# Output projection of two attention layers in matmuls of 512 columns, with two buffers of turned blocks and an output stored in two halves

## The chip, the cores and the metric

The kernel runs on the 8 cores of one Trainium2 chip. Each core computes one image of the batch of eight, on its own, with the same program; nothing is exchanged. The metric is the device time of the slowest core in microseconds (us), the median of several executions.

## The reference

Two attention layers follow one another on x of shape (8, 512, 32, 32), which is 512 channels by 1024 pixels per image, all in float32. Cut to what matters, for one image:

```python
# layer 0: group norm, then
qkv = qkv_w @ xn + qkv_b                     # 3*512 x 1024, 8 heads of 64 channels
weight = softmax((q * s).T @ (k * s))        # per head 1024 x 1024
h = proj_w @ (weight applied to v) + proj_b  # 512 x 1024
x1 = (x + h) / sqrt(2)
# layer 1: no norm, its own weights
x2 = x1 + proj(softmax(q.T k / 8) v) + b_proj
```

## The kernel before

**What stays where.** `acc` holds the 512 channels as four chunks (c = 0 to 3) of 128 partitions by 1024 pixels; it starts as x and collects the output projection. `xs` holds the layer's input as a rounded part and its remainder (HI, LO), since each projection is made of three products with fp32r operands: HI with HI, HI with LO, LO with HI. The heads are worked in four pairs p.

**A step.** A pair has 8 steps, a layer 32 (`STEPS`). In a step TensorE (PE) makes the scores of 128 rows for both heads of the pair (`scores`, 128x1024 each, three PSUM slots in turn), VectorE (DVE) takes their maximum, ScalarE (ACT) the exponential with its row sum, DVE the reciprocal, GpSimd (POOL) the scaling. A head's 128 rows of one step are a unit u; a step has units 2s and 2s+1.

**Turning.** Two steps make a quarter of the pixels (256 rows, four units). The weighting of v needs the probabilities turned. DVE turns them in 32x32 blocks (`turn`) into one of three buffers `blocks[g % 3]`, g counting the quarters of both layers (16 a layer), and SyncE (SP) then issues 16 transfers (`shuffle`) that bring the blocks to their places in `pt[g % 2]`. The first of the four turns of quarter g waits until the transfers of quarter g - 3 have landed, since they read the same buffer. This wait stands in DVE's order behind the maximum of unit 2s and ahead of that of unit 2s+1. The transfers of g wait until `pt[g % 2]` has been used by quarter g - 2. The last quarter of each layer (units 60 to 63) is turned by PE instead (`turn_unit`, with an identity); its probabilities lie in the buffer `blocks[g % 3]`.

**Weighting and projecting.** `attend` (called pv) makes the 128x256 output of one quarter of a pair in 32 records of matmuls. ACT takes it out of PSUM twice (`keep_o`: `o_hi` rounded, `o_sum` full), POOL makes the remainder `o_lo` (`rest_o`). `project_out` projects it: an item ("proj", p, quarter, part) makes two of the four channel chunks of one quarter in six matmuls of 256 columns, and DVE adds the 128x512 result to `acc` (`add_projection`).

**The order** is written by hand. `schedule` gives each step its small work: behind the scores of the next step PE runs that list in its order. pv of quarter q of pair p is in step 8p + 2q + 5, its two projection items in the two or three steps behind it (8p + 2q + 7 and + 8); from step 7 to step 30 each step has just one. What would fall behind step 30 stands in the lists `END_A`, `END_B`, `END_C`. All this small work (q, k and v projections, pv, proj) takes turns on two PSUM banks (`ps_small0`, `ps_small1`): an item can begin once the item two before it has been taken out (`small_free`). ACT takes an item out in the step behind that in which PE made it, pv behind both exponentials of that step. Adds of the last pair that complete a part of `acc` are followed by a wait for their own end (`own`) before they free the bank.

**Between the layers and at the end** ACT adds the bias and scales (`finish`) half by half; in layer 1 its second half goes as two quarters (`OUTPUT`), quarter 3 first. SP stores each piece.

The matmuls of 512 columns that the prediction compares with are those of `project_qk` (12 an item), those of 256 columns also in `project_v` (24 an item).

## Time and profile before

| | us |
|---|---|
| median of 3 executions | 495.32 (494.28 to 495.69) |
| the profiled execution | 495.4 |
| its span on the slowest core, number 7 | 493.7 |
| spans of the eight cores | 487.8 to 493.7 |
| PE busy on core 7 | 450.3 (91%) |
| DVE busy | 372.1 (75%) |
| ACT busy | 252.4 (51%) |
| POOL busy | 220.9 (45%) |

The span runs from the first to the last instruction of a core. Busy matmul time is a union of overlapping records, so the pace of PE is read from where one matmul starts to where the next does. A row of a timeline gives the start, the length, the engine, the line and, in brackets, how long the engine had been idle and for whom.

### The profile page before, as it was taken

The numbers are of one execution on the slowest core, as the hardware profiler recorded it, in microseconds if no ns is written. First come the engines' busy times: TensorE is split into PE (matmuls) and PEld (weight loads), VectorE is DVE, ScalarE is ACT, GpSimd is POOL, SyncE is SP. The second block draws the span as 40 slices with busy tenths as digits, with TensorE's granted clock in tenths as the row PEclk, the third lists the DMA queues.
The fourth block names the chain that finished last, engine by engine and source line by source line (L and its number), as shares of the span: only waits on it lengthen the run. The fifth ranks groups of instructions, "written<-read, shape, count | busy, mean of one in ns | idle before, by whom it ended". The sixth has DMA issues, their size and how long they took to land. (4 is left out here: it accounts for less than half of the span.)

```text
span 493.7 us, 8504 instructions; the slowest of 8 cores (487.8 to 493.7 us)
## 1 busy us (share of the span) xinstructions
PE 450.3 (91%) x2756; PEld 293.5 (59%) x2756; DVE 372.1 (75%) x496; ACT 252.4 (51%) x437; POOL 220.9 (45%) x211
## 2 busy tenths in 40 slices
PE   0389999999999999988999999999999999988995
PEld 0257767666565565544876766666656566544584
DVE  4675776888888885888765577688888888788842
ACT  1535565555545554544543556555544555354464
POOL 1542454545544552654332445554554554345321
PEclk9999999999999999988999999999999999998899
DMA  8400588997978897888700058779787777477763
GB/s 187 112 1 1 118 192 169 207 211 167 206 176 186 168 212 160 198 182 196 161 2 1 22 145 202 178 177 224 186 201 172 171 185 176 115 176 168 177 172 106
DMA packets 32171, 76.08 MB, mean 154 GB/s; under 512 B 10112, under 2 KB 11136, under 8 KB 32128
## 3 DMA queue, kind: packets, MB, share of 16 engines
q1 hardware_dynamic: 28384, 68.73, 59.1%
q10 hardware_dynamic: 3744, 6.82, 7.6%
q8 instruction: 22, 0.36, 0.3%
q14 instruction: 21, 0.17, 0.1%
HBM read 10.51 MB, written 2.10 MB: 26 GB/s over the span
## 5 line engine op out<-in xcount | busy, mean ns | idle before, releaser
L750 POOL TENSOR_SCALAR probs<-probs,row_inv 128x1024 f32<-128x1024 f32 x120 | 134.7, 1123 | 210.0 <-POOLq L749 108.8
L571 DVE TENSOR_REDUCE neg_max<-ps_scores 128x1 f32<-128x1024 f32 x128 | 155.2, 1213 | 85.1 <-DVEq L570 84.6
L454 ACT ACTIVATE probs<-ps_scores,neg_max 128x1024 f32<-128x1024 f32 x120 | 134.3, 1119 | 137.6 <-ACTq L450 137.1
L587 DVE STREAM_TRANSPOSE probs_blocks<-probs 128x1024 f32<-128x1024 f32 x120 | 146.8, 1223 | 0.0
L344 PE MATMUL ps_scores<-k_heads,q_heads 64*128 64x512 f32 x512 | 132.0, 635 | 14.4 <-ACT probs L454 7.4
L375 PE MATMUL ps_small<-probs_t,v_pixels 128*64 128x256 f32 x1024 | 117.4, 383 | 0.8 <-PEq L284 0.8
L375 PEld LDWEIGHTS ps_small<-probs_t,v_pixels 128*64 128x64 f32 x1024 | 72.8, 137 | 36.1 <-issue 1.6
L344 PEld LDWEIGHTS ps_scores<-k_heads,q_heads 64*128 64x128 f32 x512 | 45.2, 189 | 66.1 <-issue 47.3
L390 PEld LDWEIGHTS ps_small<-o_hi,w_o 128*128 128x128 f32 x256 | 44.6, 193 | 41.9 <-issue 41.9
L390 PE MATMUL ps_small<-o_hi,w_o 128*128 128x256 f32 x256 | 62.9, 310 | 1.2 <-PEq L284 1.1
L312 PE MATMUL ps_small<-xs,w_k 128*128 128x512 f32 x192 | 50.0, 409 | 7.1 <-DVE xs L669 6.0
L597 DVE TENSOR_TENSOR acc<-ps_small,acc 128x512 f32<-128x512 f32 x64 | 42.4, 663 | 12.9 <-DVEq L595 12.7
L326 PEld LDWEIGHTS ps_small<-w_v,xs 128*128 128x128 f32 x384 | 47.0, 191 | 6.2 <-issue 6.1
L326 PE MATMUL ps_small<-w_v,xs 128*128 128x256 f32 x384 | 49.0, 285 | 0.0
L312 PEld LDWEIGHTS ps_small<-xs,w_k 128*128 128x128 f32 x192 | 36.2, 195 | 19.0 <-DVE xs L669 7.4
L312 PE MATMUL ps_small<-xs,w_q 128*128 128x512 f32 x192 | 46.8, 393 | 0.0
L312 PEld LDWEIGHTS ps_small<-xs,w_q 128*128 128x128 f32 x192 | 35.3, 188 | 10.0 <-issue 3.0
L390 PE MATMUL ps_small<-o_lo,w_o 128*128 128x256 f32 x128 | 36.6, 286 | 0.0
L766 POOL TENSOR_TENSOR o_lo<-o_sum,o_hi 128x256 fp32r<-128x256 f32 x32 | 24.0, 749 | 15.2 <-POOLq L765 15.2
L390 PEld LDWEIGHTS ps_small<-o_lo,w_o 128*128 128x128 f32 x128 | 24.9, 195 | 0.0
L454 ACT ACTIVATION_READ_ACCUMULATOR probs<-ps_scores,neg_max 128x1 f32 x120 | 23.3, 194 | 0.0
L576 DVE RECIPROCAL row_inv<-row_sum 128x1 f32<-128x1 f32 x128 | 19.0, 148 | 3.0 <-ACT probs_blocks L454 2.6
(64 smaller groups left out, 236.7 us busy)
## 6 DMA issues: line engine op xcount, KB each, us to landing
probs_t<-probs_blocks SPq DMA_DIRECT2D x480, 128.0 KB, 3.0
w_stage<-w ACTq DMA_DIRECT2D x26, 256.0 KB, 5.0
acc<-x SPq DMA_DIRECT2D x8, 256.0 KB, 6.1
probs_t<-w SPq DMA_DIRECT2D x4, 256.0 KB, 9.0
y<-acc SPq DMA_DIRECT2D x4, 256.0 KB, 2.1
y<-acc SPq DMA_DIRECT2D x8, 128.0 KB, 1.9
w_stage<-w SPq DMA_DIRECT2D x2, 256.0 KB, 5.6
bias<-b SPq DMA_DIRECT2D x1, 12.0 KB, 8.5
```

What stands on the lines that cost most here:

```text
L312: last = nc.tensor.matmul(out[:], wt[kind][:, wl, k, :], xs[:, xl, k, halves[half]], start=n == 0, stop=n == len(terms) - 1)
L326: last = nc.tensor.matmul(out[:, i * 256:(i + 1) * 256], xs[:, xl, k, pixels], wv[:, wl, k, :], start=m == 0, stop=m == len(terms) - 1)
L344: last = nc.tensor.matmul(ps_s[(first + h) % SLOTS][:, halves[half]], qs[rows, p % 2, qb * P:(qb + 1) * P], ks[rows, p % 2, halves[half]], ...
L375: last = nc.tensor.matmul(out[h * D:(h + 1) * D, 0:256], vst[:, p, c, h * D:(h + 1) * D], pt[quarter % 2][:, :, c, h, :].rearrange("p a (b ...
L390: last = nc.tensor.matmul(out[:, i * 256:(i + 1) * 256], wo[p % 2][:, wl, 2 * part + i, :], o[:, quarter % 2, :], start=n == 0, stop=n == 2)
L454: nc.scalar.activation(probs_of(layer, u), ps_s[n % SLOTS][:], ACT.Exp, bias=neg_max[:, u % 2:u % 2 + 1], accum_out=row_sum[:, u % 2:u % 2 ...
L571: nc.vector.tensor_reduce(neg_max[:, u % 2:u % 2 + 1], ps_s[(2 * layer * STEPS + u) % SLOTS][:], AX_X, ALU.max, negate=True).then_inc(max_ ...
L576: nc.vector.reciprocal(row_inv[:, u % 8:u % 8 + 1], row_sum[:, u % 2:u % 2 + 1]).then_inc(inv_ready, 1)
L587: done = nc.vector.transpose(blocks[g % 3][:, :, :, u % 2, u // 2 % 2, :].rearrange("p t c i -> p c t i"), probs_of(layer, u).rearrange("p ...
L597: add = nc.vector.tensor_tensor(at, ps_m[n][:].rearrange("p (c q) -> p c q", c=2), at, ALU.add)
L750: nc.gpsimd.tensor_scalar(probs_of(layer, u), probs_of(layer, u), row_inv[:, u % 8:u % 8 + 1], 1.0, ALU.mult, ALU.mult).then_inc(probs_rea ...
L766: nc.gpsimd.tensor_tensor(o_lo[:, quarter % 2, :], o_sum[:, quarter % 2, :], o_hi[:, quarter % 2, :].bitcast(F32), ALU.subtract).then_inc( ...
```

## The change

Three things are changed.

1. A projection item is now ("proj", p, half, c): one channel chunk of a half of the pixels (two quarters), in three matmuls of 512 columns. The first item of a half waits for both quarters (`o_split` twice). `o_hi` and `o_lo` hold four quarters in place of two. The four items of half 0 are in steps 8p + 9 to 8p + 12, those of half 1 in 8p + 13 to 8p + 16, so that from step 9 to step 30 each step has one. Two items a layer leave steps 7 and 8; `END_A` has two more, ("proj", 2, 1, 2) and ("proj", 2, 1, 3). `END_A` ends with the four items of half 0 of the last pair, `END_C` holds the four of half 1.
2. There are two buffers of turned blocks, `blocks[g % 2]`; the first turn of quarter g waits for the landing of quarter g - 2. The probabilities of units 60 to 62 lie in `probs`, those of unit 63 in the part of `k_heads` that is free by then.
3. `finish` and the stores of layer 1 go by two halves, so 8 stores of 256 KB in place of 4 of 256 KB and 8 of 128 KB.

The core of the diff:

```diff
@@ schedule
-            step = 8 * p + 2 * quarter + 5
-            for part in range(2):
-                if step + 2 + part < STEPS - 1:
-                    items[step + 2 + part].append(("proj", p, quarter, part))
+            step = 8 * p + 2 * (quarter // 2 * 2) + 7
+            for c in (2 * (quarter % 2), 2 * (quarter % 2) + 1):
+                if step + 2 + c < STEPS - 1:
+                    items[step + 2 + c].append(("proj", p, quarter // 2, c))
...
-END_A = [("pv", 3, 1), ("turn", 60), ("proj", 3, 0, 0), ("turn", 61), ("proj", 3, 0, 1), ("turn", 62), ("turn", 63),
-         ("proj", 3, 1, 0), ("proj", 3, 1, 1)]
+END_A = ([("pv", 3, 1), ("turn", 60), ("proj", 2, 1, 2), ("turn", 61), ("proj", 2, 1, 3), ("turn", 62), ("turn", 63)]
+         + [("proj", 3, 0, c) for c in range(4)])
 END_B = [("pv", 3, 3), ("pv", 3, 2)]
-END_C = [("proj", 3, 3, 0), ("proj", 3, 3, 1), ("proj", 3, 2, 0), ("proj", 3, 2, 1)]
+END_C = [("proj", 3, 1, c) for c in range(4)]
...
@@ project_out
-                if part == 0:
-                    pe.wait_ge(o_split, 1).then_inc(o_split, -1)
+                if c == 0:
+                    pe.wait_ge(o_split, 2).then_inc(o_split, -2)
                 out = start_small(layer, key)
-                for i in range(2):
-                    for n, (wl, o) in enumerate(((HI, o_hi), (HI, o_lo), (LO, o_hi))):
-                        last = nc.tensor.matmul(out[:, i * 256:(i + 1) * 256], wo[p % 2][:, wl, 2 * part + i, :], o[:, quarter % 2, :], start=n == 0, stop=n == 2)
+                for n, (wl, o) in enumerate(((HI, o_hi), (HI, o_lo), (LO, o_hi))):
+                    last = nc.tensor.matmul(out[:], wo[p % 2][:, wl, c, :], o[:, 2 * half:2 * half + 2, :].rearrange("p q i -> p (q i)"), start=n == 0, stop=n == 2)
...
@@ turn
-                if u % 4 == 0 and g > 2:
-
-                    dve.wait_ge(landed[(g - 3) % 2], landings(g - 3))
+                if u % 4 == 0 and g > 1:
+
+                    dve.wait_ge(landed[g % 2], landings(g - 2))
...
@@ add_projection
-                at = acc[:, 2 * part:2 * part + 2, quarter_cols(quarter)]
-                add = nc.vector.tensor_tensor(at, ps_m[n][:].rearrange("p (c q) -> p c q", c=2), at, ALU.add)
-                if p == PAIRS - 1 and quarter in ((1, 2, 3) if layer + 1 == LAYERS else (1, 2)):
+                at = acc[:, c, halves[half]]
+                add = nc.vector.tensor_tensor(at, ps_m[n][:], at, ALU.add)
+                if p == PAIRS - 1:
                     own(add)
                     dve.sem_inc(small_free[n], 1)
-                    dve.sem_inc(acc_done, 2)
+                    dve.sem_inc(acc_done, 1)
```

The first place is PE's order in steps 6 to 8 of layer 0 (the piece begins with the pv of step 5 and ends with the scores of step 10). Before:

```order
L375 MATMUL ps_small<-probs_t,v_pixels 64x256 x16
L344 MATMUL ps_scores<-k_heads,q_heads 128x512 x4
L326 MATMUL ps_small<-w_v,xs 128x256 x24
L344 MATMUL ps_scores<-k_heads,q_heads 128x512 x4
L390 MATMUL ps_small<-o_hi,w_o 128x256
L390 MATMUL ps_small<-o_lo,w_o 128x256
L390 MATMUL ps_small<-o_hi,w_o 128x256 x2
L390 MATMUL ps_small<-o_lo,w_o 128x256
L390 MATMUL ps_small<-o_hi,w_o 128x256
L375 MATMUL ps_small<-probs_t,v_pixels 64x256 x16
L344 MATMUL ps_scores<-k_heads,q_heads 128x512 x4
L390 MATMUL ps_small<-o_hi,w_o 128x256
```

And now:

```order
L370 MATMUL ps_small<-probs_t,v_pixels 64x256 x16
L339 MATMUL ps_scores<-k_heads,q_heads 128x512 x4
L321 MATMUL ps_small<-w_v,xs 128x256 x24
L339 MATMUL ps_scores<-k_heads,q_heads 128x512 x4
L370 MATMUL ps_small<-probs_t,v_pixels 64x256 x16
L339 MATMUL ps_scores<-k_heads,q_heads 128x512 x4
L321 MATMUL ps_small<-w_v,xs 128x256 x24
L339 MATMUL ps_scores<-k_heads,q_heads 128x512 x4
L384 MATMUL ps_small<-o_hi,w_o 128x512
L384 MATMUL ps_small<-o_lo,w_o 128x512
L384 MATMUL ps_small<-o_hi,w_o 128x512
```

The projection items of steps 7 and 8 are gone from there; the first stands in step 9.

The second place is PE's order at the end of layer 0, from the last turned units (`turn` 62 and 63) to the two pv of `END_B`. Before, two items stand between them:

```order
L360 MATMUL ps_scores<-ident,probs_blocks 128x128 x16
L390 MATMUL ps_small<-o_hi,w_o 128x256
L390 MATMUL ps_small<-o_lo,w_o 128x256
L390 MATMUL ps_small<-o_hi,w_o 128x256 x2
L390 MATMUL ps_small<-o_lo,w_o 128x256
L390 MATMUL ps_small<-o_hi,w_o 128x256 x2
L390 MATMUL ps_small<-o_lo,w_o 128x256
L390 MATMUL ps_small<-o_hi,w_o 128x256 x2
L390 MATMUL ps_small<-o_lo,w_o 128x256
L390 MATMUL ps_small<-o_hi,w_o 128x256
L375 MATMUL ps_small<-probs_t,v_pixels 64x256 x32
```

And now four:

```order
L355 MATMUL ps_scores<-ident,k_heads 128x128 x8
L384 MATMUL ps_small<-o_hi,w_o 128x512
L384 MATMUL ps_small<-o_lo,w_o 128x512
L384 MATMUL ps_small<-o_hi,w_o 128x512 x2
L384 MATMUL ps_small<-o_lo,w_o 128x512
L384 MATMUL ps_small<-o_hi,w_o 128x512 x2
L384 MATMUL ps_small<-o_lo,w_o 128x512
L384 MATMUL ps_small<-o_hi,w_o 128x512 x2
L384 MATMUL ps_small<-o_lo,w_o 128x512
L384 MATMUL ps_small<-o_hi,w_o 128x512
L370 MATMUL ps_small<-probs_t,v_pixels 64x256 x32
```

Behind the two pv four items follow in both kernels; the first of them projected the output of the first pv alone, and now projects that of both.

The third place is DVE's order in layer 0 around the first turn of quarter 4 (step 9), with the numbers of the buffers. Before:

```order
L571 TENSOR_REDUCE neg_max<-ps_scores2 128x1
L576 RECIPROCAL row_inv<-row_sum 128x1
L587 STREAM_TRANSPOSE probs_blocks0<-probs0 128x8x4x32
L571 TENSOR_REDUCE neg_max<-ps_scores0 128x1
L576 RECIPROCAL row_inv<-row_sum 128x1
L587 STREAM_TRANSPOSE probs_blocks1<-probs1 128x8x4x32
L597 TENSOR_TENSOR acc<-ps_small1,acc 128x2x256
L571 TENSOR_REDUCE neg_max<-ps_scores1 128x1
```

And now:

```order
L561 TENSOR_REDUCE neg_max<-ps_scores2 128x1
L566 RECIPROCAL row_inv<-row_sum 128x1
L577 STREAM_TRANSPOSE probs_blocks1<-probs0 128x8x4x32
L561 TENSOR_REDUCE neg_max<-ps_scores0 128x1
L566 RECIPROCAL row_inv<-row_sum 128x1
L577 STREAM_TRANSPOSE probs_blocks0<-probs1 128x8x4x32
L561 TENSOR_REDUCE neg_max<-ps_scores1 128x1
```

The turn of quarter 4 goes into buffer 0 in place of 1, the one that quarter 2 had, and the add behind it is gone from this step.

## Rows read from the trace of the kernel before

**Rows 1.** The page: busy us, share of the span, instructions.

```profile
PE 450.3 (91%) x2756; PEld 293.5 (59%) x2756; DVE 372.1 (75%) x496; ACT 252.4 (51%) x437; POOL 220.9 (45%) x211
```

**Rows 2.** Timeline of PE, layer 0, step 8: start, us, engine, line, count.

```profile
94.89 0.39 PE L390 MATMUL ps_small<-o_hi,w_o 128*128 128x256 f32 x1
95.11 0.28 PE L390 MATMUL ps_small<-o_lo,w_o 128*128 128x256 f32 x1
...
95.70 3.03 PE L326 MATMUL ps_small<-w_v,xs 128*128 128x256 f32 x24
```

**Rows 3.** Timelines, layer 0: exponential of step 27, then scores of step 28.

```profile
210.25 1.12 ACT L454 ACTIVATE probs<-ps_scores,neg_max 128x1024 f32<-128x1024 f32 x1 [1.58 <-ACTq L450]
...
211.51 3.66 PE L344 MATMUL ps_scores<-k_heads,q_heads 64*128 64x512 f32 x8 [1.85 <-ACT probs L454]
```

**Rows 4.** Windows view: us, busy of PE, PEld, DVE, ACT, POOL, PEclk, DMA.

```profile
211.00:216.00 5.00, 4.49 (x14) 1.95 (x14) 3.94 (x6) 2.19 (x5) 2.33 (x3) 0.66 0.92 203
```

**Rows 5.** Timeline of PE, layer 0, projections of step 22, scores of 24.

```profile
181.80 2.91 PE L312 MATMUL ps_small<-xs,w_k 128*128 128x512 f32 x12
184.55 2.88 PE L312 MATMUL ps_small<-xs,w_q 128*128 128x512 f32 x12
188.34 1.99 PE L344 MATMUL ps_scores<-k_heads,q_heads 64*128 64x512 f32 x8 [0.91 <-issue]
```

**Rows 6.** Transfers of layer 0's quarters 2, 9, layer 1's 3: issues, landing.

```profile
L265 SPq DMA_DIRECT2D probs_t<-probs_blocks x16: 507/580/1328, 81.8 to 92.9; - x16
DMA to landing us min/median/max: 2.5/4.5/5.7
...
L265 SPq DMA_DIRECT2D probs_t<-probs_blocks x16: 507/576/1163, 168.2 to 178.3; - x16
DMA to landing us min/median/max: 2.3/5.4/6.7
...
L265 SPq DMA_DIRECT2D probs_t<-probs_blocks x16: 507/576/1720, 325.8 to 336.7; - x16
DMA to landing us min/median/max: 2.3/3.8/4.1
```

**Rows 7.** Timeline of DVE: first turns of quarters 4, 11, layer 1's 5.

```profile
96.31 1.23 DVE L587 STREAM_TRANSPOSE probs_blocks<-probs 128x1024 f32<-128x1024 f32 x1
...
100.79 1.22 DVE L571 TENSOR_REDUCE neg_max<-ps_scores 128x1 f32<-128x1024 f32 x1 [0.34 <-DVEq L570]
...
182.41 1.23 DVE L587 STREAM_TRANSPOSE probs_blocks<-probs 128x1024 f32<-128x1024 f32 x1
...
340.14 1.23 DVE L587 STREAM_TRANSPOSE probs_blocks<-probs 128x1024 f32<-128x1024 f32 x1
```

**Rows 8.** Timeline of PE, layer 0: scores of step 11, k of step 10.

```profile
105.09 1.99 PE L344 MATMUL ps_scores<-k_heads,q_heads 64*128 64x512 f32 x8
...
107.82 2.90 PE L312 MATMUL ps_small<-xs,w_k 128*128 128x512 f32 x12
```

**Rows 9.** Timeline of ACT, layer 0: pv of step 9, q of step 22.

```profile
106.16 0.47 ACT L479 ACTIVATE o_hi<-ps_small,bias 128x256 fp32r<-128x256 f32 x1
...
187.55 0.69 ACT L462 ACTIVATE q_heads<-ps_small,bias 128x512 f32<-128x512 f32 x1 [0.88 <-ACTq L461]
```

**Rows 10.** Timeline of PE at the end of layer 0.

```profile
243.71 0.36 PE L390 MATMUL ps_small<-o_hi,w_o 128*128 128x256 f32 x1
...
245.81 7.13 PE L375 MATMUL ps_small<-probs_t,v_pixels 128*64 128x256 f32 x64 [0.42 <-PEq L284]
252.86 0.39 PE L390 MATMUL ps_small<-o_hi,w_o 128*128 128x256 f32 x1
...
255.36 0.36 PE L390 MATMUL ps_small<-o_hi,w_o 128*128 128x256 f32 x1 [0.19 <-PEq L284]
...
257.45 3.00 PE L312 MATMUL ps_small<-xs,w_k 128*128 128x512 f32 x12 [0.34 <-PEq L284]
```

**Rows 11.** Timeline of DVE, end of layer 0: last add before the two pv.

```profile
245.95 0.69 DVE L597 TENSOR_TENSOR acc<-ps_small,acc 128x512 f32<-128x512 f32 x1 [0.44 <-DVEq L595]
```

More of the change, by code:

```diff
@@ L110, in build @@
         probs = [sb(f"probs{i}", [P, T]) for i in range(3)]
-        blocks = [sb(f"probs_blocks{i}", [P, 4, NB // 4, 2, 2, QUAD]) for i in range(3)]
+        blocks = [sb(f"probs_blocks{i}", [P, 4, NB // 4, 2, 2, QUAD]) for i in range(2)]
         pt = [sb(f"probs_t{i}", [P, 4, NC8, 2, 2 * QUAD]) for i in range(2)]
         o_sum = sb("o_sum", [P, 2, 256])
-        o_hi = sb("o_hi", [P, 2, 256], F32R)
+        o_hi = sb("o_hi", [P, 4, 256], F32R)
         ident = sb("ident", [P, P])
-        o_lo = sb("o_lo", [P, 2, 256], F32R)
+        o_lo = sb("o_lo", [P, 4, 256], F32R)
         averager = sb("averager", [P, P])
@@ L177, in build @@
         halves = [slice(0, HALF), slice(HALF, T)]
-        OUTPUT = [halves[0], slice(3 * 256, T), slice(HALF, 3 * 256)]
         FIRST_W = [("k", 0), ("q", 0), ("v", 0), ("v", 1)]
@@ L270, in _ @@
                     shuffle(layer * QUARTERS + n)
-            for pixels in OUTPUT:
+            for pixels in halves:
                 for c in range(KC):
@@ L359, in turn_unit @@
                     for c in range(4 * half, 4 * half + 4):
-                        last = nc.tensor.transpose(turned_slot(layer, u)[:, c * P:(c + 1) * P], probs_of(layer, u)[:, c * P:(c + 1) * P], ident[:])
+                        last = nc.tensor.transpose(turned_slot(layer, u)[:, c * P:(c + 1) * P], probs_of(u)[:, c * P:(c + 1) * P], ident[:])
                     last.then_inc(to_dve if half else to_act, 1)
@@ L379, in project_out @@
             def project_out(layer, key):
[L381 to L382 removed]
+                _, p, half, c = key
+                if (half, c) == (0, 0):
                     pe.wait_ge(w_ready["o"], 1).then_inc(w_ready["o"], -1)
[L385 to L386 removed]
+                if c == 0:
+                    pe.wait_ge(o_split, 2).then_inc(o_split, -2)
                 out = start_small(layer, key)
[L388 to L390 removed]
+                for n, (wl, o) in enumerate(((HI, o_hi), (HI, o_lo), (LO, o_hi))):
+                    last = nc.tensor.matmul(out[:], wo[p % 2][:, wl, c, :], o[:, 2 * half:2 * half + 2, :].rearrange("p q i -> p (q i)"), start=n == 0, stop=n == 2)
                 last.then_inc(to_dve, 1)
@@ L450, in exps @@
                 act.wait_ge(max_ready, 1).then_inc(max_ready, -1)
-                if u >= 4 * SHUFFLED and u % 4 == 0:
-                    free = layer * QUARTERS + u // 4 - 3
-                    act.wait_ge(landed[free % 2], landings(free))
-                nc.scalar.activation(probs_of(layer, u), ps_s[n % SLOTS][:], ACT.Exp, bias=neg_max[:, u % 2:u % 2 + 1],
+                nc.scalar.activation(probs_of(u), ps_s[n % SLOTS][:], ACT.Exp, bias=neg_max[:, u % 2:u % 2 + 1],
                                      accum_out=row_sum[:, u % 2:u % 2 + 1]).then_inc(exp_done, 1)
@@ L478, in keep_o @@
                 act.sem_inc(pt_used, 1)
-                nc.scalar.activation(o_hi[:, quarter % 2, :], ps_m[n][:, 0:256], ACT.Identity, bias=bias_at(layer, p, 2))
+                nc.scalar.activation(o_hi[:, quarter, :], ps_m[n][:, 0:256], ACT.Identity, bias=bias_at(layer, p, 2))
                 own(nc.scalar.activation(o_sum[:, quarter % 2, :], ps_m[n][:, 0:256], ACT.Identity, bias=bias_at(layer, p, 2)))
@@ L553, in _ @@
                     take(layer, key)
-                for pixels in (halves[1:] if layer + 1 < LAYERS else OUTPUT[1:]):
-                    for c in range(KC):
-                        finish(layer, pixels, c)
+                for c in range(KC):
+                    finish(layer, halves[1], c)
                 if layer + 1 < LAYERS:
```

21 lines of the change are left out of this document (8 added, 13 removed).

## The prediction

> **What bounds the kernel now.** I read the page first: TensorE (PE) is busy 91% of the span, VectorE (DVE) 75% [rows 1]. A busy share is no bound by itself, so I went through PE's timeline step by step. From step 0 to 26 of both layers one small item starts where the one before it ends: in step 8 the six matmuls of a projection item start at 94.89 and the v projection at 95.70, with no idle time in a row between [rows 2]. The exceptions are scores that wait some 0.9 us for q or k of their own pair, as those of step 24 [rows 5]. PE sets the pace there, and what is taken from or put on PE in these steps counts in full, as long as nobody is late for it. In steps 26 to 30 this is different. Twice a layer (four times in all) the small work is one projection item alone, and the scores wait for an exponential: those of step 28 for 1.85 us [rows 3]. After such a wait the granted clock of core 7 was 0.66 in the mean over 211 to 216 us, so a part ran at 1.2 GHz [rows 4], and the scores show 3.66 us for the 1.99 that they take in other steps [rows 3, 5]: a wait can cost some 1.7 us on top of itself. A second kind of stretch not bound by columns is the end of a layer, where the order of a few items and their takers decides. So three questions matter: what an item costs on PE, who is late for PE in the loop, and how the end of a layer runs.
>
> **Part 1: three matmuls of 512 columns for six of 256.** The columns stay the same. An item took 95.70 - 94.89 = 0.81 us; the second matmul starts 0.22 behind the first, so the other five take 0.118 each [rows 2]. For 512 columns the nearest row is k of step 22: twelve in 184.55 - 181.80 = 2.75, so 0.229 each [rows 5]. The first of an item behind the scores keeps its extra 0.10. The new item is 3 x 0.229 + 0.10 = 0.79, a gain of 0.02 for each of the 44 items in the loops: -0.9 us. The bounds are 0, and 0.12 x 44 = 5.3 should the extra 0.10 vanish. The weight loads that are saved lie beside other matmuls at either size, or 0.229 would not be so near to twice 0.118. The Trainium skill (TensorE: Matmul & The Clock Gate, Back-to-back issue gap) puts the sustained pace at 512 columns at about 131 ns. An estimate by that figure would be an item of 3 x 0.131 + 0.10 = 0.49, and 14 us gained in 44 items; here the trace disagrees with its 0.229, and this is weighed as a rival below.
>
> **Part 2: two items leave steps 7 and 8 and come back at the end.** In the loop that is -0.81 x 2 = -1.6 us a layer, if the steps stay bound by PE. DVE also has two adds less there, and those of the moved items come later.
>
> **Part 3: two buffers.** The first turn of a quarter now waits for the transfers of the quarter two before. It stands on DVE ahead of the maximum of the second unit, the other turns, the add, and so ahead of the exponentials, of what ACT takes out behind them, and of the next scores. Was there room? I set the landing against the turn. Quarter 2 of layer 0 was issued until 92.9 and took up to 5.7 more: landed by 98.6 [rows 6]. The first turn of quarter 4 was at 96.31 [rows 7], and would now be at 95.5 with the item of step 7 gone. The transfers don't move with it, since they begin when pv of quarter 0 has been taken out, before step 7. So DVE waits 3.1 us. From that turn to the maximum of unit 20 DVE had 100.79 - 96.31 - 0.34 idle = 4.14 of work [rows 7], less an add of 0.6 that is gone: the maximum starts at 102.15. Its exponential starts 1.35 later (the maximum's 1.22 and about 0.1), and the scores of step 11 start 211.51 - 210.25 = 1.26 behind an exponential they wait for [rows 3]: at 104.75. Without a wait they would start at 105.09 - 1.62 = 103.47 [rows 8], so PE loses 1.3. Next, k of step 10 needs the bank of pv of step 9, which ACT takes out behind the exponentials. ACT took it at 106.16 [rows 9] and does so 1.36 later now, at 107.5; two operations of 0.47 and a hand-over, some 1.1, make 108.6. PE would be there at 107.82 - 1.62 + 1.3 = 107.5 [rows 8]: another 1.1. Together 2.4 lost where 1.6 was gained: +0.8 us.
>
> Quarter 9 of layer 0: issued until 178.3, up to 6.7 to landing, 185.0 [rows 6]; first turn of quarter 11 at 182.41 [rows 7]: 2.6 us of waiting. Behind it stand the maximum and exponential of unit 47 and then, on ACT, the taking of q of step 22, for which the scores of step 24 wait already 0.91 [rows 5]. ACT was idle 0.88 before it, and with 0.1 more of overlap the rest, 1.6 us, reaches PE [rows 9]: +1.6.
>
> Layer 1, quarter 3: issued until 336.7, up to 4.1 more, 340.8 [rows 6], and 0.6 earlier with step 7's add gone: 340.2. The first turn of quarter 5 was at 340.14 [rows 7], now 338.5: 1.7 of waiting, of which the idle time of DVE and the spare time of the bank leave some 0.8. I take 0.8 between the ends 0 and 1.7, so layer 1's loop is -1.6 + 0.8 = -0.8. In the other quarters (28 wait in all) the same comparison left from none to 5 us of room, or a wait below 1 us that DVE's idle time of 0.3 to 1.1 a step takes up.
>
> The Trainium skill advises to double-buffer so that transfers and work overlap (Trainium Kernel Development and Optimization, Best Practices). An estimate by that rule has part 3 at nothing, 4.8 us below my sum; the rows above disagree in three of the places where I looked, since transposing, 11 us of issuing and a landing of up to 6.7 fill nearly all of the 24 us that two quarters take.
>
> **Part 4: the end of a layer.** Before, two items follow the turned units at 243.71, and pv starts at 245.81 after 0.42 of waiting for its bank [rows 10]. Now there are four items in a row. Each add of them is followed by a wait for its own end, 0.69 + 0.44 = 1.13 us from one to the next [rows 11]. With two banks the third item starts at 245.81 as pv did, its add at 247.08, and pv at 248.08 (an add's start plus 0.99): +2.27.
>
> Then the two pv, 252.86 - 245.81 = 7.05, as before. Behind them the first item now needs the output of both. Before, the item that needed the second pv started at 255.36, which is 2.5 us behind the end of the pv [rows 10]: two operations on ACT, one on POOL, the hand-overs. The 2.5 were covered by two items that had only waited for the first pv. That cover is gone: +2.5. Of the four items behind, the first two used to be held up by that same wait and are not now: from the first item to the next k it was 257.45 - 252.86 = 4.59 [rows 10]; now DVE's adds set it, 1.13 to the first add, 2 x 1.13 to the third, 0.99 to k: 4.38, so -0.2. The end costs 2.27 + 2.5 - 0.2 = +4.6 us, two items included, that is 3.0 net. The end of layer 1 has the same order and reads the same to 0.02: +4.6 for its last add. Bounds for each: 2.3, if the handing over of the second pv is somehow hidden, and 6.5 with a drop of the clock.
>
> **Part 5: finish and stores.** The last finish is one operation of 512 columns for two of 256, its store twice as large. I take 0, within 0.3 either way.
>
> **Part 6: the clock.** The two waits of 2.5 us and the three in the loops are new chances for what rows 3 and 4 show. Four waits of 1.85 cost core 7 that price each time, most other cores never. I take one more on the slowest core, +1.6; ends 0 and 5.
>
> **Sum.** -0.9 + 0.8 + 1.6 - 0.8 + 4.6 + 4.6 + 0 + 1.6 = +11.5, on the profiled execution's own 495.4 us (its span 493.7 and 1.7 around it), which is 0.1 above the median. Forecast 506.8.
>
> **Rivals.**
> (a) *The transfers are never late.* The time to landing varies, with medians of 3.8 to 5.4 us in the three quarters [rows 6]; if it is 2 to 3 us shorter in these places, part 3 costs nothing and part 6 hardly: 506.8 - 4.8 - 1.6 = 500.4, with the ends of the layers left. Against it: the room was already negative with three buffers.
> (b) *The waits feed each other.* A late turn makes the next transfers late and so the turns two quarters on. If 12 more of the 28 waiting quarters lose 0.5 us each, 512.8. Against it: DVE has idle time in each step.
> (c) *Faster.* A matmul of 512 columns costs hardly more than one of 256, since the loading of weights sets the pace in the items. Then an item halves, 0.40 x 44 = 17.6 us gained in the loops where part 1 has 0.9: 490.1. It decides the sign from a pace of 0.14 us on (0.81 - 0.26 = 0.55 for an item; 44 x 0.26 = 11.5 us and part 1). Against it: 0.229 for 512 columns [rows 5].
> (d) *No change.* The end is hidden: a wait moved from one place to another on PE, because the next layer's first k waited for its input anyway. It started 0.34 behind a bank, not behind `xs` [rows 10]; and layer 1 has nothing behind its end. With (a): about 496.
>
> **How the numbers follow.** The forecast (502.5 to 510) has 0.50, (a) 0.22, (b) and worse clocks 0.15, (c) 0.05, (d) 0.04; the remaining 0.04 are stretches between (a) and (d). The range leaves out (c), (d) and the worse half of (b): 499.5 to 513. A measurement of this kernel can tell about 0.3% from no change. Faster by more 0.06, within 0.05, slower 0.89.
>
> **What would show it.** In the profile after: k and q rows unchanged, projection rows at about 0.23 from start to start (part 1; 0.14 would be (c)). On PE in step 10 a wait of about 1.3 before the scores of step 11 and 1.1 before k; before the scores of step 24 an idle time of 2.5 for 0.91 (part 3; none is (a)). On PE at each layer's end two waits in the four items ahead of pv, then 2.5 us idle ahead of the projection behind pv (part 4). Cores with more stretches of granted clock below 1 (part 6). I am wrong if pv or the scores themselves change their length, or if DVE's turns get slower because two buffers lie closer together.

## The result and the profile after

| us | before | after |
|---|---|---|
| median of the slowest core, 4 executions each | 495.5 (494.3 to 497.3) | 506.15 (505.1 to 506.8) |
| the profiled execution | 495.4 | 506.24 |
| its span on the slowest core | 493.7 (core 7) | 504.5 (core 1) |
| mean of its eight spans | 490.1 | 501.2 |

The changed kernel takes 1.021 times as long (1.018 to 1.024): slower, though the interval leaves open whether by 2% or a little less. That is 0.65 us below the forecast of 506.8 and inside the range. The total hides terms that were off and almost cancel, so the rows count for more than the sum. Of the executions used below, one of experiment 1's 12 and one of the kernel before, in which the cores of one die ran at a lower clock, are left out.

The page and the grouped lines of after, slowest core: busy us, share, instructions; then the turns and the first and third matmuls of the projection items, with their busy time and mean ns, and the idle time before them.

```profile
PE 450.2 (89%) x2564; PEld 277.8 (55%) x2564; DVE 372.8 (74%) x496; ACT 252.7 (50%) x433; POOL 220.6 (44%) x211
...
L577 DVE STREAM_TRANSPOSE probs_blocks<-probs 128x1024 f32<-128x1024 f32 x120 | 146.9, 1224 | 7.1 <-DMA probs_t<-probs_blocks 6.9
L384 PE MATMUL ps_small<-o_hi,w_o 128*128 128x512 f32 x128 | 56.7, 448 | 7.4 <-PEq L279 7.4
```

The same two groups before:

```profile
L587 DVE STREAM_TRANSPOSE probs_blocks<-probs 128x1024 f32<-128x1024 f32 x120 | 146.8, 1223 | 0.0
...
L390 PE MATMUL ps_small<-o_hi,w_o 128*128 128x256 f32 x256 | 62.9, 310 | 1.2 <-PEq L284 1.1
```

PE is as busy as before [rows 1] in a span that is 10.8 longer: the change added waiting, not work. On DVE, turns now wait 6.9 us for transfers, where none waited. On PE, projection items wait 7.4 us for a bank or an operand, where they waited 1.2.

To see where it stands I divided PE's timeline at the starts of the scores. "Slowest" is core 1 after less core 7 before; "mean" is the difference of the means over eight cores.

| stretch | predicted | slowest | mean |
|---|---|---|---|
| start and steps 0 to 8, both layers | 0 | +0.2 | +0.2 |
| layer 0, steps 8 to 14 (parts 2, 3) | +0.8 | 0.0 | -0.4 |
| steps 14 to 23, both layers (part 1) | -0.4 | -0.3 | -0.3 |
| layer 0, step 23 to 24 (part 3) | +1.6 | +4.0 | +1.8 |
| layer 0, steps 24 to 31 (part 6, rest of part 1) | +1.1 in both layers | -1.8 | +1.0 |
| end of layer 0 (part 4) | +4.6 | +4.4 | +4.2 |
| layer 1, steps 8 to 14 (parts 2, 3) | -0.8 | -0.2 | -0.8 |
| layer 1, steps 24 to 31 | (in the +1.1) | 0.0 | +0.9 |
| end of layer 1 (part 4) | +4.6 | +4.6 | +4.5 |
| sum | +11.5 | +10.9 | +11.1 |

The last column compares one execution with one. The profiled execution of the kernel before was a good one: the mean of its eight spans is 490.1, and 491.2 over all executions. For after it is 501.2 and 500.6. So the mean core loses 9.4 us rather than 11.1.

**Step 9 to 11, layer 0.** DVE's turn and PE behind it, against [rows 7, 8].

```profile
98.08 1.25 DVE L577 STREAM_TRANSPOSE probs_blocks<-probs 128x1024 f32<-128x1024 f32 x1 [2.41 <-DMA probs_t<-probs_blocks]
```

```profile
104.13 1.99 PE L339 MATMUL ps_scores<-k_heads,q_heads 64*128 64x512 f32 x8 [0.41 <-ACT probs L445]
...
107.98 2.29 PE L307 MATMUL ps_small<-xs,w_k 128*128 128x512 f32 x9 [0.97 <-PEq L279]
```

The turn waits 2.41, the scores 0.41 and k 0.97: 1.4 where two items of 0.8 are gone. The transfers had landed by 98.1 here, when the turn starts, not 98.6.

**Steps 22 to 24, layer 0,** against [rows 5, 6, 7]. PE first, then DVE, then the transfers of quarter 9 (issues from 168.3 to 178.6, landing at most 6.3 later) and the window between the two scores (in the window's row 0.87 is PEclk, behind the busy times of the five engines; the other numbers stand as in [rows 4], and the last is GB/s).

```profile
179.09 1.99 PE L339 MATMUL ps_scores<-k_heads,q_heads 64*128 64x512 f32 x8
181.01 0.50 PE L384 MATMUL ps_small<-o_hi,w_o 128*128 128x512 f32 x1
181.35 0.40 PE L384 MATMUL ps_small<-o_lo,w_o 128*128 128x512 f32 x1
181.58 0.39 PE L384 MATMUL ps_small<-o_hi,w_o 128*128 128x512 f32 x1
181.81 2.89 PE L307 MATMUL ps_small<-xs,w_k 128*128 128x512 f32 x12
186.88 4.58 PE L307 MATMUL ps_small<-xs,w_q 128*128 128x512 f32 x12 [2.18 <-PEq L279]
192.38 1.56 PE L339 MATMUL ps_scores<-k_heads,q_heads 64*128 64x512 f32 x6 [0.91 <-issue]
```

```profile
184.92 1.24 DVE L577 STREAM_TRANSPOSE probs_blocks<-probs 128x1024 f32<-128x1024 f32 x1 [2.40 <-DMA probs_t<-probs_blocks]
186.09 0.65 DVE L587 TENSOR_TENSOR acc<-ps_small,acc 128x512 f32<-128x512 f32 x1
186.66 1.21 DVE L561 TENSOR_REDUCE neg_max<-ps_scores 128x1 f32<-128x1024 f32 x1
```

```profile
L260 SPq DMA_DIRECT2D probs_t<-probs_blocks x16: 507/577/1257, 168.3 to 178.6; - x16
...
DMA to landing us min/median/max: 2.3/4.7/6.3
```

```profile
179.10:192.40 13.30, 10.21 (x39) 6.85 (x37) 6.51 (x8) 5.70 (x10) 4.06 (x4) 0.87 1.01 216
```

178.6 + 6.3 = 184.9, and there the turn starts, after 2.40 of waiting (2.6 predicted). Behind it stands the add of step 22's projection item, to 186.74, and q starts at 186.88: items take turns on two banks, so q (the second behind the item) needs the bank that this add frees. PE idles 2.18 before q. Then q takes 4.58 for the 2.88 of [rows 5], with a granted clock of 0.87 in the stretch. The scores of step 24 wait 0.91 as before.

**The end of layer 0** on PE, against [rows 10].

```profile
245.89 0.48 PE L384 MATMUL ps_small<-o_hi,w_o 128*128 128x512 f32 x1
...
247.97 0.47 PE L384 MATMUL ps_small<-o_hi,w_o 128*128 128x512 f32 x1 [0.44 <-PEq L279]
...
249.10 0.47 PE L384 MATMUL ps_small<-o_hi,w_o 128*128 128x512 f32 x1 [0.20 <-PEq L279]
...
250.24 7.13 PE L370 MATMUL ps_small<-probs_t,v_pixels 128*64 128x256 f32 x64 [0.22 <-PEq L279]
...
259.79 0.47 PE L384 MATMUL ps_small<-o_hi,w_o 128*128 128x512 f32 x1 [2.42 <-PEq L279]
...
261.86 0.47 PE L384 MATMUL ps_small<-o_hi,w_o 128*128 128x512 f32 x1 [0.45 <-PEq L279]
...
264.13 2.98 PE L307 MATMUL ps_small<-xs,w_k 128*128 128x512 f32 x12 [0.20 <-PEq L279]
```

The two waits among the four items ahead of pv, 2.42 of idle time behind it, and 264.13 - 259.79 = 4.34 from the first item behind it to the next k.

**The clock.** Two windows of core 1: as in [rows 4], a mean of 0.66 over 5 us.

```profile
227.00:232.00 5.00, 5.00 (x21) 2.00 (x19) 5.00 (x8) 2.42 (x4) 2.54 (x3) 0.66 0.95 245
449.00:454.00 5.00, 4.53 (x13) 1.61 (x15) 4.03 (x6) 2.15 (x5) 2.29 (x3) 0.66 0.73 169
```

In the profiled executions, the eight cores together had 10 such stretches at 1.2 GHz before, four each on cores 4 and 7, one each on cores 1 and 3, none on the other four. After there are 29, two to five on each core. In the loops each costs some 1.6 us: steps 24 to 31 take 40.67 without one and 42.2 to 42.6 with one. At the end of layer 1 it is less: 34.0 and 34.3 without one, 34.6 to 35.0 with one. The contrast of 10 to 29 is larger than usual: the granted clock, a mean over the eight cores, was 0.995 in that one execution before and 0.992 over all of them, and 0.986 after in both.

### The profile page after: what moved, and what is told of

Same layout as the page of the kernel before. It is cut to its first block and busy times, and to the rows that moved or that the text cites. A ratio compares the mean times of both kernels' runs of the same rounds, so it can differ in the third digit from the quotient of the medians.

```text
span 504.5 us, 8107 instructions; the slowest of 8 cores (496.2 to 504.5 us)
## 1 busy us (share of the span) xinstructions
PE 450.2 (89%) x2564; PEld 277.8 (55%) x2564; DVE 372.8 (74%) x496; ACT 252.7 (50%) x433; POOL 220.6 (44%) x211
## 5 line engine op out<-in xcount | busy, mean ns | idle before, releaser
L740 POOL TENSOR_SCALAR probs<-probs,row_inv 128x1024 f32<-128x1024 f32 x126 | 141.6, 1124 | 221.6 <-POOLq L739 118.4
L445 ACT ACTIVATE probs<-ps_scores,neg_max 128x1024 f32<-128x1024 f32 x126 | 141.1, 1120 | 149.3 <-ACTq L444 148.7
L339 PE MATMUL ps_scores<-k_heads,q_heads 64*128 64x512 f32 x512 | 130.2, 627 | 15.0 <-ACT probs L445 7.8
L384 PE MATMUL ps_small<-o_hi,w_o 128*128 128x512 f32 x128 | 56.7, 448 | 7.4 <-PEq L279 7.4
L384 PEld LDWEIGHTS ps_small<-o_hi,w_o 128*128 128x128 f32 x128 | 24.5, 191 | 50.1 <-issue 47.0
L307 PE MATMUL ps_small<-xs,w_q 128*128 128x512 f32 x192 | 48.4, 402 | 2.2 <-PEq L279 2.2
L307 PEld LDWEIGHTS ps_small<-xs,w_q 128*128 128x128 f32 x192 | 36.9, 194 | 13.4 <-issue 5.6
L384 PE MATMUL ps_small<-o_lo,w_o 128*128 128x512 f32 x64 | 25.8, 403 | 0.0
L445 ACT ACTIVATION_READ_ACCUMULATOR probs<-ps_scores,neg_max 128x1 f32 x126 | 24.4, 193 | 0.0
L470 ACT ACTIVATE o_hi<-ps_small,bias 128x256 fp32r<-128x256 f32 x32 | 15.0, 469 | 13.1 <-ACTq L468 13.1
```

Of the source, the lines that this page charges most:

```text
L307: last = nc.tensor.matmul(out[:], wt[kind][:, wl, k, :], xs[:, xl, k, halves[half]], start=n == 0, stop=n == len(terms) - 1)
L339: last = nc.tensor.matmul(ps_s[(first + h) % SLOTS][:, halves[half]], qs[rows, p % 2, qb * P:(qb + 1) * P], ks[rows, p % 2, halves[half]], ...
L384: last = nc.tensor.matmul(out[:], wo[p % 2][:, wl, c, :], o[:, 2 * half:2 * half + 2, :].rearrange("p q i -> p (q i)"), start=n == 0, stop ...
L445: nc.scalar.activation(probs_of(u), ps_s[n % SLOTS][:], ACT.Exp, bias=neg_max[:, u % 2:u % 2 + 1], accum_out=row_sum[:, u % 2:u % 2 + 1]). ...
L740: nc.gpsimd.tensor_scalar(probs_of(u), probs_of(u), row_inv[:, u % 8:u % 8 + 1], 1.0, ALU.mult, ALU.mult).then_inc(probs_ready, 1)
```

## The experiments

All are compared with runs of the kernel before on the same chip. The median is that of the slowest core; since stretches of low clock fall on one core or another, I also give the mean over all cores and executions of a kernel, which is steadier (standard error 0.1 to 0.4): 491.2 before, 500.6 after.

**1. Two buffers alone,** on the kernel before. The probabilities of units 60 to 63 lie as in the changed kernel.

```diff
-        blocks = [sb(f"probs_blocks{i}", [P, 4, NB // 4, 2, 2, QUAD]) for i in range(3)]
+        blocks = [sb(f"probs_blocks{i}", [P, 4, NB // 4, 2, 2, QUAD]) for i in range(2)]
...
-                if u % 4 == 0 and g > 2:
-                    dve.wait_ge(landed[(g - 3) % 2], landings(g - 3))
+                if u % 4 == 0 and g > 1:
+                    dve.wait_ge(landed[g % 2], landings(g - 2))
```

> The kernel before with the two buffers of turned blocks alone (part 3); projection items, lists and output as before. My theory: the first turn of a quarter waits for late landings, mostly in step 9 and 11 and in step 23 of layer 0, where in the changed kernel steps 22 and 23 together took 4.0 us longer; some in layer 1; I expect +4 to +8 us on 495.5, so 500 to 503.5. Rival: the landings were late only because the change moves items out of steps 7 and 8, or they are covered: within 1.5 us of 495.5.

Measured: 496.06 against 495.98, ratio 1.0007 (0.999 to 1.002); mean over cores +0.4, with a standard error of 0.3. A miss. The waits are there. On core 0, turns in the grouped lines, then q of step 22 in PE's timeline:

```profile
L581 DVE STREAM_TRANSPOSE probs_blocks<-probs 128x1024 f32<-128x1024 f32 x120 | 146.9, 1224 | 6.4 <-DMA probs_t<-probs_blocks 6.4
```

```profile
188.53 2.98 PE L309 MATMUL ps_small<-xs,w_q 128*128 128x512 f32 x12 [2.32 <-PEq L281]
```

So the mechanism of step 22 needs only the two buffers. But step 23 to 24 grows by 2.6 and 1.9 on two cores and by 0.1 or less on four, 0.75 in the mean; layer 0's steps 8 to 14 grow by 0.3 in the mean, layer 1's by 0.1. Core 0 lost 3.8 us by such waits, had one stretch of low clock and came to 494.1. Before, cores 4 and 7 came to 493.7 with no such wait and four stretches of low clock. So the slowest core was slow already, for another reason, and waits on others need hardly lift it. That is not the whole: the mean over cores has no such mask and moved by 0.4 only, though the losses in this one trace are 1.2 in the mean. Why the other executions lost less is not known.

**2. Three buffers in the changed kernel.** To make room `o_lo` is left out: its product reads `o_hi`, in the same three matmuls, so the output has the product with `o_hi` twice in place of the remainder's and is wrong, and layer 1 works on other data; POOL writes its difference back into `o_sum`.

```diff
-                for n, (wl, o) in enumerate(((HI, o_hi), (HI, o_lo), (LO, o_hi))):
+                for n, (wl, o) in enumerate(((HI, o_hi), (HI, o_hi), (LO, o_hi))):
...
-                if u % 4 == 0 and g > 1:
-                    dve.wait_ge(landed[g % 2], landings(g - 2))
+                if u % 4 == 0 and g > 2:
+                    dve.wait_ge(landed[(g - 3) % 2], landings(g - 3))
```

> The changed kernel with three buffers again and everything else kept. To make room, the remainder of the output is formed in place in o_sum and the product with it reads o_hi in its place, so the output is not the reference's; number, size and order of all instructions stay. My theory: the waits in the loops (about 0.1 + 4.0 + 1.4 us over what the moved items give) and some clock go: 506.2 - 5 to 8 = 498 to 501; no wait of a turn for a transfer. Rival (the ends of the layers hold the whole loss, the clock the rest): 505 to 507.

Measured: 500.26, ratio 1.0105 (1.007 to 1.014); mean 497.1.

```profile
L576 DVE STREAM_TRANSPOSE probs_blocks<-probs 128x1024 f32<-128x1024 f32 x120 | 146.9, 1224 | 0.0
```

No turn waits. Steps 8 to 14 take 34.44 on every core in both layers, 1.66 less than before, and step 23 to 24 takes 9.26 on all. So the missing third buffer costs the changed kernel 1.0% or 5 us by the two ratios and 3.5 in the mean over cores, where alone (experiment 1) it costs 0.4. (That the other data of layer 1 leave the time alone is not shown; steps 14 to 23 take 56.25 in both.) The two parts of the change are not independent. In the traces, steps 8 to 14 account for 2.1 of the mean cost after (1.3 + 0.8) and for 0.4 in experiment 1: as I read it, with two items gone the turns come up to 1.66 earlier against transfers that begin as before. Why step 23 to 24 costs 1.8 in the one and 0.75 in the other is not settled; 0.4 of it are two low clocks after.

**3. The last half by quarters.** In the changed kernel, the four items behind the two pv are again those of 256 columns, quarter 3 first.

```diff
-END_C = [("proj", 3, 1, c) for c in range(4)]
+END_C = [("projq", 3, 3, 0), ("projq", 3, 3, 1), ("projq", 3, 2, 0), ("projq", 3, 2, 1)]
```

> The changed kernel with the four items behind the two pv of each layer's end projected by quarters again (quarter 3 first, then 2, two chunks an item, 256 columns), and all else kept. My theory: the two items of quarter 3 cover again what the second pv needs on ScalarE and GpSimd: the idle time of 2.5 us behind the pv goes, the four items take 4.6 in place of 4.3 us, so -2.3 us a layer: 501 to 502.5. Rival (VectorE's adds or the next layer's input set the end anyway): 505.5 to 506.5, with the wait in another place. One in three that a clock drop more or less shifts either by 1.6.

Measured: 501.22, ratio 1.0099 (1.008 to 1.012); mean 495.8. PE behind the pv:

```profile
250.90 7.13 PE L370 MATMUL ps_small<-probs_t,v_pixels 128*64 128x256 f32 x64 [0.19 <-PEq L279]
257.96 0.39 PE L395 MATMUL ps_small<-o_hi,w_o 128*128 128x256 f32 x1
...
259.32 0.36 PE L395 MATMUL ps_small<-o_hi,w_o 128*128 128x256 f32 x1 [0.39 <-PEq L279]
...
260.46 0.35 PE L395 MATMUL ps_small<-o_hi,w_o 128*128 128x256 f32 x1 [0.19 <-PEq L279]
```

The first item starts right where the pv ends, the wait of 2.4 is gone, and the stretch from the last scores of layer 0 to the next layer's is 2.2 shorter (38.79 to 36.56 on most cores). The end of layer 1 is 1.7 shorter in the mean. That is the second half of part 4 on its own. The measured ratio is 1.1% below that of the changed kernel, 5.4 us (4.8 in the mean over cores), more than 2.2 + 1.7. In the means of the two traces the rest lies outside the edited ends: 1.1 less in step 23 to 24 of layer 0, where the transfers were less late, and 0.9 less in steps 24 to 31 of both layers, with 17 stretches of low clock in all for 29; steps 8 to 14 take 1.0 more. The steps of layer 0 run before any edited item, so the difference there is one of executions.

**4. Six matmuls of 256 columns** for the three of 512, all else as changed.

```diff
-                    last = nc.tensor.matmul(out[:], wo[p % 2][:, wl, c, :], o[:, 2 * half:2 * half + 2, :].rearrange("p q i -> p (q i)"), start=n == 0, stop=n == 2)
+                        last = nc.tensor.matmul(out[:, i * 256:(i + 1) * 256], wo[p % 2][:, wl, c, :], o[:, 2 * half + i, :], start=n == 0, stop=n == 2)
```

> The changed kernel with each projection item made in six matmuls of 256 columns (one for each quarter) in place of three of 512. My theory: 0.02 us an item, +0.9 us in all: 506.5 to 507.5. Rival (loading of weights sets the pace): +0.2 us or more for each of the 44 items in the loops, 515 or more. Second rival: nothing at all, 506.2.

Measured: 503.85, ratio 1.0157 (1.014 to 1.018); mean 499.4. The nine items of steps 14 to 23 go from 56.25 back to 56.40, 0.017 each, as expected; the total is 2.3 below the changed kernel instead of a little above it. In this trace there are 25 stretches of low clock for 29 and step 23 to 24 took 10.3 for 11.1 in the mean. Why the slightly longer items go with less of both stays open: four executions are few, and no run here separates the two. What the run does exclude is that matmuls of 512 columns saved anything beyond 0.02 an item.

**5. The add ahead of the first turn,** all else as changed.

```diff
                     if step:
                         inverse(layer, 2 * step - 1)
-                        turn(layer, 2 * step - 2)
                     for key in projections:
                         add_projection(layer, key)
+                    if step:
+                        turn(layer, 2 * step - 2)
```

> The changed kernel with VectorE's add of the projection ahead of the first turn of a step in place of behind it. Theory: in step 23 of layer 0 the add of step 22's item stood behind the waiting turn and held the PSUM bank of q, which is why TensorE lost 4.0 us there and not the 1.6 that I had predicted; with the add ahead of the turn 2.2 us of that and the drop of the clock behind it (1.7) go: 502 to 504.5. Rival: the maximum of the second unit is what matters, which the add doesn't move: 506, and the same 4 us in step 23.

Measured: 503.76, ratio 1.017 (1.014 to 1.020); mean 498.5, 2.0 below the changed kernel. Step 23 to 24 is 9.24 on six cores and 9.45 and 10.08 on the other two. On the six that shows nothing of the order, since their transfers had landed when the turn came. The two others (3 and 5) had a late landing. Core 5, DVE and PE:

```profile
183.21 0.67 DVE L587 TENSOR_TENSOR acc<-ps_small,acc 128x512 f32<-128x512 f32 x1
185.60 1.25 DVE L577 STREAM_TRANSPOSE probs_blocks<-probs 128x1024 f32<-128x1024 f32 x1 [1.72 <-DMA probs_t<-probs_blocks]
```

```profile
185.32 2.88 PE L307 MATMUL ps_small<-xs,w_q 128*128 128x512 f32 x12
189.95 1.99 PE L339 MATMUL ps_scores<-k_heads,q_heads 64*128 64x512 f32 x8 [1.75 <-issue]
```

The turn waits 1.72, q starts without a wait all the same, and the scores behind it lose 0.84 (1.75 for 0.91). The cores of the changed kernel and of the two experiments with the add first (this one and experiment 8) give the rule. The loss is what step 23 to 24 takes beyond 9.26 (turn first) or 9.24 (add first).

| order on DVE | wait of the turn | loss of PE |
|---|---|---|
| turn first (after) | 0.35, 0.88, 1.18, 1.18, 1.21, 1.43 | 0.36, 0.89, 1.21, 1.23, 1.25, 1.44 |
| turn first, with a low clock (after) | 2.40, 2.58 | 4.02, 4.19 |
| add first (experiments 5 and 8) | 1.08, 1.72, 1.78, 2.26, 2.47, 3.26 | 0.21, 0.84, 0.91, 1.39, 1.61, 2.40 |

With the turn first PE loses the whole wait; with the add first it loses the wait less 0.87. This shows the add as what carried DVE's wait to PE. How much of the 2.0 us in the mean is the order stays open: in after all eight cores had a late landing here, and in this trace two, in part because the turn now comes 0.6 later, behind the add.

**6. Four weight loads left out.** To see whether transfers land late because of the weight loads, four loads that ACT issues in steps 19 to 22 of layer 0 are not made: v of pairs 0 and 1, k and q of pair 0 for layer 1, which then computes with old weights.

```diff
+LEFT_OUT = (11, 12, 13, 14)
...
-            for kind, g in found:
+            for kind, g in found if n not in LEFT_OUT else []:
```

> The changed kernel with four loads of weights in each layer's second half left out (the last two v, k and q of the next layer in layer 0 among them; stale weights are rounded in their place, so layer 1's input projections are wrong). Theory: the transfers of quarter 9 land up to 6.7 us after their issue because the loads of steps 19 to 22 share the 16 DMA engines with them; without the loads they land within 3 us as layer 1's do, and steps 22 and 23 take 9.3 us from scores to scores on every core: -2 to -4 us on the slowest, 502 to 504. Rival (the lateness is that of the shuffle itself, which is as long without loads): steps 22 and 23 still take up to 13 us, 506.

Measured: 503.82, ratio 1.0145 (1.011 to 1.018); mean 499.1. Transfers of quarter 9 on core 0:

```profile
L261 SPq DMA_DIRECT2D probs_t<-probs_blocks x16: 507/591/1420, 169.4 to 179.6; - x16
...
DMA to landing us min/median/max: 2.2/2.4/3.4
```

They land at most 3.4 after their issue for 6.3 (3.4 to 3.8 on the eight cores, for 5.2 to 6.6 in after), and step 23 to 24 takes 9.26 on all cores. The slowest core, 4, lost elsewhere: a turn of layer 1's step 9 waited for transfers that needed up to 8.5, next to loads of layer 1 that are still made, and scores behind it waited.

```profile
335.33 1.25 DVE L579 STREAM_TRANSPOSE probs_blocks<-probs 128x1024 f32<-128x1024 f32 x1 [5.09 <-DMA probs_t<-probs_blocks]
```

```profile
341.39 1.99 PE L340 MATMUL ps_scores<-k_heads,q_heads 64*128 64x512 f32 x8 [2.32 <-ACT probs L446]
```

So the weight loads are what makes quarter 9 late. The Trainium skill (DMA: Bandwidth & Descriptors, Issuing engines are not separate DMA queues) says that transfers issued by SyncE and by ScalarE run on the same engines and interleave; the two landings, 6.3 and 3.4, agree.

**7. The kernel before with two items a layer one step later,** so that steps 26 and 28 have two of them and steps 25 and 27 none. This is aimed at the wait of [rows 3], which the change leaves in place.

```diff
+LATER = ((2, 1), (2, 2))
...
-                if step + 2 + part < STEPS - 1:
-                    items[step + 2 + part].append(("proj", p, quarter, part))
+                at = step + 2 + (1 if (p, quarter) in LATER else part)
+                if at < STEPS - 1:
+                    items[at].append(("proj", p, quarter, part))
```

> The kernel before with two items a layer put one step later: (2, 1, 0) from step 25 to 26 and (2, 2, 0) from 27 to 28, the steps in which TensorE waits 1.85 us for an exponential. Theory: these 0.8 us an item are covered there, four times, and the waits that are left, 1.0 us, make the clock drop less often: -3.2 us and up to -3 more on the slowest core, 490 to 493. Rival: two adds in a row on VectorE delay the second maximum and the wait only grows: 495 to 496.

Measured: **491.15, ratio 0.9904 (0.988 to 0.993)**; mean 487.7. It beats both kernels, as expected (490 to 493). PE on core 4:

```profile
211.38 1.99 PE L346 MATMUL ps_scores<-k_heads,q_heads 64*128 64x512 f32 x8 [1.13 <-ACT probs L456]
...
222.25 1.99 PE L346 MATMUL ps_scores<-k_heads,q_heads 64*128 64x512 f32 x8 [0.85 <-ACT probs L456]
...
233.92 2.40 PE L377 MATMUL ps_small<-probs_t,v_pixels 128*64 128x256 f32 x10 [2.34 <-PEq L286]
```

The scores of step 28 wait 1.13 for 1.85 and take 1.99 for the 3.66 of [rows 3]. Steps 24 to 31 take 39.56 and 39.25 on every core, where before they took 40.76 to 44.04, and no core has a stretch of low clock in them. Part of it is given back: pv of quarter 13 now waits for its transfers (2.34 here), and the stretch behind step 31 grows by 0.9 in layer 0 and 0.6 in layer 1, in the mean. How the gain splits between the waits and the clock is read from the traces only: 4 stretches of low clock for 10, and a granted clock of 0.997 for 0.992 over all executions.

**8. Experiments 3 and 5 together.**

> The changed kernel with two things undone or mended at once, the items behind the two pv by quarters (as e3_end_by_quarters) and the add ahead of the first turn (as e5_add_before_turn). If the two losses are separate, their gains add: 506.2 - 4.9 - 2.4 = 498.9, range 497.5 to 500.5. Rival (both only shift which core is slowest): 500.5 to 502.

Measured: 500.64, ratio 1.01 (1.008 to 1.012); mean 495.6, as with experiment 3 alone (495.8). The time is what the rival had. The add first gave 2.0 in the mean alone and nothing here. One reason can be seen in this trace: the turn of quarter 11 waited 1.8 to 3.3 on four cores, and 0.3 to 2.0 on five in experiment 3. On core 0:

```profile
188.53 1.25 DVE L590 STREAM_TRANSPOSE probs_blocks<-probs 128x1024 f32<-128x1024 f32 x1 [3.26 <-DMA probs_t<-probs_blocks]
```

```profile
192.90 3.33 PE L339 MATMUL ps_scores<-k_heads,q_heads 64*128 64x512 f32 x8 [3.31 <-issue]
```

Here the add is out of the way and the wait goes the way of the prediction: turn, maximum, exponential, then the taking of q on ACT. The scores lose 2.40 (3.31 for 0.91) of a wait of 3.26. Which of the two ways carries the wait depends on the order on DVE, not on how late the transfers are: see the table of experiment 5. Why they were later in this execution is not known.

**9. Experiments 2 and 3 together.**

> The changed kernel with three buffers (as e2_three_buffers, with the remainder's product left out in the same way) and the items behind the two pv by quarters. What is left of the change is the width of the matmuls in the loops, the two moved items a layer and the four items ahead of the two pv. Theory: 500.3 - 4.8 = 495.5, range 494 to 497, so the loss is then accounted for. Rival (something in the width or in the buffers' places costs more): 498 or more.

Measured: 497.73, ratio 1.0045 (1.003 to 1.006); mean 494.2, 0.7 above the range that theory gave and still short of the rival's. What is left over the kernel before: the four items ahead of the two pv, in both layers. Steps 24 to 31 of layer 1 were 44.2 to 44.3 on six cores (two stretches of low clock each) where before they were 40.75 on six; this is more than the expectation had. Nor do the two gains add: alone they were 3.5 (experiment 2) and 4.8 (experiment 3) in the mean, together 6.4. What brings the low clocks is open.

**10. Experiment 7 with the add first.**

> The kernel before with the two items a layer put one step later (as e7_before_later_items) and VectorE's adds ahead of the first turn of a step. Theory: the 0.3 us that TensorE waits for a bank behind pv of step 27, and part of the 0.5 to 0.9 ahead of the scores behind it, go; the clock as in e7: 490 to 491, 0 to 1 us below e7. Rival: the adds delay the turns and by that the transfers for which the last pv waits, so 491 to 492.

Measured: 491.57, ratio 0.9934 (0.991 to 0.996); mean 488.2. No gain over experiment 7, and above the 490 to 491 of the theory. Steps 24 to 31 take 39.57 and 39.25, as there; the wait for a bank behind the pv of step 27 (0.35 and 0.36) and the 0.85 ahead of the scores behind it stay. With three buffers, as before, no turn waits that the add could be moved ahead of.

## Why the prediction came out as it did

**Part 1** (0.02 us an item) held: the items' matmuls start 0.23 apart in after (181.35, 181.58, 181.81), and experiment 4 puts the gain at 0.017. **Rival (c)** is false.

**Part 2** (-1.6 a layer) held: -1.66 in experiment 2.

**Part 3, steps 8 to 14.** Right mechanism, sizes too high by 0.8 in layer 0: the scores of step 11 lost 0.4, not 1.3, mainly since the transfers had landed 0.6 earlier than in the trace before. What DVE did from the turn on came out as worked out, and k lost 0.97 for 1.1. Layer 1 predicted -0.8, measured -0.2 on the slowest core and -0.8 in the mean. The comparison of the other quarters was too kind: the first turn of layer 0's quarter 5 waited 0.6 to 1.5 on six cores, and that of layer 1's quarter 4 0.3 to 2.5 on seven.

**Part 3, quarter 9: the step that failed.** "Behind it stand the maximum and exponential of unit 47 and then, on ACT, the taking of q of step 22", with 0.88 of idle time to absorb a part, +1.6. I had followed the wait through ACT alone, although the start of part 3 lists the add behind the turn. The add holds the bank that q of this step needs, so q itself started late, with no idle time to absorb it: PE lost the whole 2.40, where 2.6 less 0.98 was forecast, and the drop of the clock, 1.6, fell into q as well: +4.0 on the slowest core. The table of experiment 5 shows both ways; with the add first the forecast's subtraction is right (0.87). In the mean over cores it was +1.8, as the landing differs from core to core and from one execution to the next.

**Part 4** held in each term. From the first of the four items (245.89) to pv it is 4.35, where 248.08 - 243.71 = 4.37 was worked out. Behind pv PE idles 2.42 for 2.5, and from there to k it is 4.34 for 4.38. Experiment 3 takes the wait of 2.42 back. The 2.27 of the four items ahead of the pv is read from the trace alone; no experiment moves them back. **Rival (d)** is false.

**Part 5** shows in no term: the end of layer 1 came to +4.56, all of it part 4.

**Part 6: wrong on the slowest core.** I took one more stretch of low clock there, +1.6. Both slowest cores have four, so the term is nothing: the stretch in step 23 to 24 is a part of the +4.0, and steps 24 to 31 of layer 0 have one instead of two (-1.8). What changed is the number of cores that have them, 10 stretches to 29 in all in the profiled executions. Of the 19 more, 12 lie in steps 23 to 31 and add 12 x 1.6 / 8 = 2.4 to the mean core; the seven at the ends of the layers cost less each. On the slowest core, which had its four before, they add hardly anything. What brings them is not shown: there are 27 without any turn that waits (experiment 2) and 17 with the end by quarters (experiment 3).

**The sum is close partly by luck.** On the slowest core quarter 9 cost 0.8 more than forecast without its clock and layer 1's steps 8 to 14 cost 0.6 more; layer 0's steps 8 to 14 cost 0.8 less and the clock 1.6 less.

**Rival (a)** (500.4, no transfer late) did not come, though experiment 2, which removes the lateness, gives 500.26. **Rival (b)** did not come: steps 14 to 23 take 56.25 to 56.27 on every core in both layers, so no wait passed on into them.

That two buffers cost 4.8 us (the sum of part 3) whatever else is changed was my reading of them as an addend. Experiments 1 and 2 show an interaction: 0.4 alone, 3.5 in the mean with the items moved. The Trainium skill (Trainium Kernel Development and Optimization, Best Practices) advises to double-buffer for overlap; measured, two buffers were nearly enough in the kernel before, and 1.0% short in the changed one.

## What to carry to other kernels

When a wait is added to an engine, list every instruction behind it and, for each, the PSUM bank or buffer that it frees; the shortest way to the bounding engine carries the wait, and an add can be shorter than the exponential. Put instructions that free a bank ahead of those that wait for a transfer (here worth 2.0 us in the mean over cores in experiment 5, and nothing in experiments 8 and 10). A projection that needs two results to start has no cover for the hand-over of the second: keep the last ones of a layer in small pieces, as in experiment 3. Look at short waits of the bounding engine for what they do to the clock behind them; experiment 7 gained 4.8 us (3.5 in the mean over cores) by moving four items, with the same work.

## What the runs showed of the hardware that was not expected

- A time that is the slowest of eight cores takes up losses on other cores for nothing: with two buffers alone core 0 lost 3.8 us in two places and came to 494.1, where four stretches of low clock had brought others to 493.7 before. The mean over cores shows small effects more steadily.
- The time from issue to landing of these transfers of the same shape went from 2.2 to 8.5 us in one kernel (experiment 6), and the cores of one execution differ in which quarters are late: in after, layer 0's quarter 5 waited on six of eight.
- Scores behind a wait of 1.13 ran at full clock (experiment 7: 1.99), and so did q behind a wait of 2.32 (experiment 1: 2.98), while q behind one of 2.18 did not (after: 4.58). The length of the wait alone does not tell which waits the clock answers.
